# Attention on one core: maxima over 1,024 columns, exponentials of 512, and value products of four heads in two column halves

**Profiler page.** How to read it: one execution, slowest core, us unless ns; L and a number is a source line. 1 busy time by engine, 2 the same in 40 slices (tenths; PEclk the granted TensorE clock), 3 DMA queues, 4 the chain that set the end, 5 groups by cost and what they waited for, 6 DMA issues and landing times. The chain is left out here.

```text
span 5342.5 us, 106807 instructions
## 1 busy us (share of the span) xinstructions
PE 4699.4 (88%) x33390; PEld 2897.7 (54%) x33390; DVE 3979.5 (74%) x9003; ACT 2336.7 (44%) x6484; POOL 1351.1 (25%) x1984
## 2 busy tenths in 40 slices
PE   4888988988888988988888988985679999999799
PEld 3566666666666666666666666664512222222345
DVE  5788888888888888888888888885577776676333
ACT  0444454444444454444444444442125454455221
POOL 0233333333333333333333333332100000000111
PEclk6899999999999999999999999997779999999899
DMA  2000000000000000000000000000010000000000
GB/s 68 16 19 11 18 16 11 18 11 18 18 11 18 15 15 16 11 18 15 15 18 11 18 17 11 18 11 17 15 25 12 13 12 13 13 12 7 36 8 8
DMA packets 122939, 87.08 MB, mean 16 GB/s; under 512 B 49201, under 2 KB 115761, under 8 KB 122434
## 3 DMA queue, kind: packets, MB, share of 16 engines
q1 hardware_dynamic: 122818, 85.54, 5.6%
HBM read 41.82 MB, written 6.03 MB: 9 GB/s over the span
## 5 line engine op out<-in xcount | busy, mean ns | idle before, releaser
L1757 DVE TENSOR_REDUCE half_max<-m_ps 128x1 f32<-128x512 f32 x1024 | 688.9, 688 | 287.6 <-PE m_ps L1594 285.2
L975 DVE SCALAR_TENSOR_TENSOR conv<-raw,taps,conv 128x256 f32<-128x256 f32 x1536 | 757.2, 539 | 0.0
L1690 ACT ACTIVATE probs<-s_ps 128x1024 f32<-128x1024 f32 x512 | 496.6, 1021 | 520.7 <-PE s_ps L1607 518.9
L520 PE MATMUL bank<-h_in,w_qkv 128*128 128x256 f32 x2048 | 581.2, 407 | 11.0 <-DMA h_in<-h_res 11.0
L1625 PE MATMUL pv_ps<-probs,v_unit 128*32 128x512 f32 x2048 | 522.9, 606 | 0.4 <-ACT probs L1690 0.4
L1594 PE MATMUL m_ps<-k_rows,q_rows 96*128 96x512 bf16 x1024 | 409.4, 400 | 41.0 <-DMA k_rows<-ones_row 28.9
L988 DVE COPY_PREDICATED z_neg<-block_masks_sb,bank 128x512 f32<-128x512 int32 x512 | 375.1, 733 | 63.0 <-PE bank L541 62.5
L880 ACT ACTIVATE r_blk<-bank 32x128 f32<-32x128 f32 x1536 | 406.3, 265 | 13.6
L520 PEld LDWEIGHTS bank<-h_in,w_qkv 128*128 128x128 f32 x2048 | 349.6, 190 | 107.1 <-issue 62.3
L1150 POOL TENSOR_TENSOR squares<-qkv 128x512 f32<-128x512 f32 x128 | 138.7, 1084 | 1019.6 <-DVE qkv L980 1019.6
L876 ACT ACTIVATE r_cmp<-bank 128x128 f32<-128x128 f32 x512 | 141.4, 276 | 548.1 <-PE bank L555 548.1
(11 more groups left out here) (264 smaller groups left out, 9611.2 us busy)
## 6 DMA issues: line engine op xcount, KB each, us to landing
h_in<-h_res SPq DMA_DIRECT2D x128, 256.0 KB, 2.5
q_rows<-qk_rows SPq DMA_DIRECT2D x288, 32.0 KB
w_qkv<-in_L_attn_W_qkvz SPq DMA_DIRECT2D x16, 512.0 KB, 4.0
w_z<-in_L_attn_W_qkvz SPq DMA_DIRECT2D x16, 256.0 KB, 2.9
w_out<-in_L_attn_W_out SPq DMA_DIRECT2D x16, 256.0 KB, 3.1
wmod<-in_L_wmod SPq DMA_DIRECT2D x2, 1536.0 KB, 8.1
qk_rows<-qk_parts SPq DMA_DIRECT2D x16, 192.0 KB, 2.2
k_rows<-qk_rows SPq DMA_DIRECT2D x144, 16.0 KB
```

What stands on the lines that cost most here:

```text
L520: mm = pe.matmul(out, w_qkv[:, k, ct * P:(ct + 1) * P], h_in[p][:, k].rearrange("p b t -> p (b t)"), start=(k == 0), stop=(k == KT - 1))
L975: dve.scalar_tensor_tensor(dst, src, w, dst, ALU.mult, ALU.add).then_inc(dve_conv, 1)
L1690: act.activation(probs[slot % 2][:, 2 * pair:2 * pair + 2, :].rearrange("p h q -> p (h q)"), s_ps[pair][:], ACT.Exp, scale=float(HD) ** -0 ...
L1757: dve.tensor_reduce(half_max[:, n // 32, n // 2 % 16, n % 2:n % 2 + 1], m_ps[n % 2][:], AX.X, ALU.max).then_inc(red, 1)
```

**Old kernel.**

- median of 3 runs: 5,338.84 us (5,336.63 to 5,349.26)
- the profiled execution: 5,344.29 us, span 5,342.5 us
- busy over the span: TensorE 88%, VectorE 74%, ScalarE 44%, GpSimd 25%
- maxima of 128x512, L1757: x1024, 688.9 us busy, mean 688 ns
- exponentials of 128x1024, L1690: x512, 496.6 us busy, mean 1,021 ns
- value products, L1625: x2048, 522.9 us busy, mean 606 ns
- score products for the maxima, L1594: x1024, 409.4 us busy, mean 400 ns
- score products, L1607: x1024, 307.1 us busy, mean 382 ns

**Computes.**

```python
NH, NG = (32, 8); HD = 8
q, k, v = h @ Wq + bq, h @ Wk + bk, h @ Wv + bv
k, v = jnp.repeat(k, 4, axis=1), jnp.repeat(v, 4, axis=1)
scores = jnp.einsum('bhqd,bhkd->bhqk', q, k) / jnp.sqrt(HD)
probs = jax.nn.softmax(scores, axis=-1)
out = jnp.einsum('bhqk,bhkd->bhqd', probs, v)
```

**Patch.** The scores for the maxima go to two PSUM tiles of 1,024 columns instead of 512: two products fill one, and one VectorE reduction reads all 1,024 columns straight into `row_max`. The joining of two halves and its semaphore are gone. The transposed scores go to two tiles of 512 columns instead of 1,024, one head each, and ScalarE takes exponentials of 512 columns. The value products, before two heads of 512 columns and then the other two, become four heads of 256 query columns and then four heads of the other 256, with the third score product between. Small VectorE work moves to other places of the loop.

```diff
-        s_ps = [... psum_tensor(f"s_ps{k}", [P, 1024], F32) for k in range(2)]
-        m_ps = [... psum_tensor(f"m_ps{k}", [P, 512], F32) for k in range(2)]
+        s_ps = [... psum_tensor(f"s_ps{k}", [P, 512], F32) for k in range(2)]
+        m_ps = [... psum_tensor(f"m_ps{k}", [P, T], F32) for k in range(2)]
...
-                        pe.wait_ge(red, 64 * u + n - 1)
-                    pe.matmul(m_ps[n % 2][:], q_rows[p][0:DATA, hq, h, qt * P:(qt + 1) * P],
-                              k_rows[p][0:DATA, hf * 512:(hf + 1) * 512], start=True, stop=True).then_inc(mm_m, 1)
+                        pe.wait_ge(red, 32 * u + t - 1)
+                    for hf in range(T // 512):
+                        mm = pe.matmul(m_ps[t % 2][:, hf * 512:(hf + 1) * 512], q_rows[p][0:DATA, hq, h, qt * P:(qt + 1) * P],
+                                       k_rows[p][0:DATA, hf * 512:(hf + 1) * 512], start=True, stop=True)
+                    mm.then_inc(mm_m, 1)
...
-                        pe.wait_ge(exp, 2 * SLOTS * (u - 1) + 2 * slot + pair - 1)
-                    for hh in range(2):
-                        mm = pe.matmul(s_ps[pair][:, hh * 512:(hh + 1) * 512], k_rows[p1][:, kc * P:(kc + 1) * P],
-                                       q_rows[p1][:, hq, 2 * pair + hh, :], start=True, stop=True)
-                    mm.then_inc(mm_s, 1)
+                        pe.wait_ge(exp, 4 * SLOTS * (u - 1) + 4 * slot + h - 1)
+                    pe.matmul(s_ps[h % 2][:], k_rows[p1][:, kc * P:(kc + 1) * P],
+                              q_rows[p1][:, hq, h, :], start=True, stop=True).then_inc(mm_s, 1)
...
-                    for h in (2 * pair, 2 * pair + 1):
-                        mm = pe.matmul(pv_ps[32 * h:32 * h + 32, :], v_unit[buf][:, kc, :], probs[slot % 2][:, h, :],
-                                       start=(kc == 0), stop=(kc == KC - 1))
+                    side = slice(256 * part, 256 * (part + 1))
+                    for h in range(4):
+                        mm = pe.matmul(pv_ps[32 * h:32 * h + 32, side], v_unit[buf][:, kc, :], probs[slot % 2][:, h, side],
+                                       start=(kc == 0 and part == 0), stop=(kc == KC - 1), skip_group_check=True)
...
                 for slot in range(SLOTS):
-                    maximum(4 * slot)
+                    maximum(2 * slot)
                     scores(slot, 0)
-                    maximum(4 * slot + 1)
                     scores(slot, 1)
-                    maximum(4 * slot + 2)
                     attend(slot, 0)
-                    maximum(4 * slot + 3)
+                    scores(slot, 2)
                     attend(slot, 1)
+                    scores(slot, 3)
+                    maximum(2 * slot + 1)
...
-                        for pair in range(2):
-                            act.wait_ge(mm_s, 2 * n + pair + 1)
-                            act.activation(probs[slot % 2][:, 2 * pair:2 * pair + 2, :].rearrange("p h q -> p (h q)"), s_ps[pair][:],
+                        for h in range(4):
+                            act.wait_ge(mm_s, 4 * n + h + 1)
+                            act.activation(probs[slot % 2][:, h, :], s_ps[h % 2][:],
                                            ACT.Exp, scale=float(HD) ** -0.5).then_inc(exp, 1)
...
-                        dve.tensor_reduce(half_max[:, n // 32, n // 2 % 16, n % 2:n % 2 + 1], m_ps[n % 2][:], AX.X, ALU.max).then_inc(red, 1)
+                        dve.tensor_reduce(row_max[hq][:, t % 16:t % 16 + 1], m_ps[t % 2][:], AX.X, ALU.max).then_inc(red, 1)
```

More of the change, by code:

```diff
@@ L1497, in attention_phase @@
         ones_row = sb("ones_row", [PARTS, T], BF16)
-        half_max = sb("half_max", [P, QH, 16, 2])
         row_max = [sb(f"row_max{h}", [P, 16]) for h in range(QH)]
@@ L1504, in attention_phase @@
         rden = sb("rden", [P, 16])
-        s_ps = [ctx.enter_context(nc.psum_tensor(f"s_ps{k}", [P, 1024], F32)) for k in range(2)]
-        m_ps = [ctx.enter_context(nc.psum_tensor(f"m_ps{k}", [P, 512], F32)) for k in range(2)]
+        s_ps = [ctx.enter_context(nc.psum_tensor(f"s_ps{k}", [P, 512], F32)) for k in range(2)]
+        m_ps = [ctx.enter_context(nc.psum_tensor(f"m_ps{k}", [P, T], F32)) for k in range(2)]
         pv_ps = ctx.enter_context(nc.psum_tensor("pv_ps", [P, 512], F32))
@@ L1510, in attention_phase @@
         ld_m = [[sem(f"at_ldm{p}_{h}") for h in range(QH)] for p in range(BUF)]
-        init, mm_m, red, rmax, mx_t, nmax, mm_s, exp, mm_pv, o_sb, o_tr, den, att, vcp, ld_one = (
-            sem("at_" + n) for n in ("init", "mm_m", "red", "rmax", "mx_t", "nmax", "mm_s", "exp", "mm_pv", "o_sb", "o_tr",
+        init, mm_m, red, mx_t, nmax, mm_s, exp, mm_pv, o_sb, o_tr, den, att, vcp, ld_one = (
+            sem("at_" + n) for n in ("init", "mm_m", "red", "mx_t", "nmax", "mm_s", "exp", "mm_pv", "o_sb", "o_tr",
                                      "den", "att", "vcp", "ld_one"))
@@ L1535, in load @@
                 if not first:
-                    sp.wait_ge(mm_s, (u - (BUF - 1)) * 2 * SLOTS)
+                    sp.wait_ge(mm_s, (u - (BUF - 1)) * 4 * SLOTS)
                 for j in range(PARTS):
@@ L1583, in body, with maximum, scores @@
                 p1, p2 = (p - 1) % BUF, (p - 2) % BUF
-                def maximum(n):
+                def maximum(t):
                     if not cur:
                         return
-                    t, hf = n // 2, n % 2
                     hq, h, qt = t // 16, t // 4 % 4, t % 4
-                    if prev or n >= 2:
-                        pe.wait_ge(red, 64 * u + n - 1)
-                    pe.matmul(m_ps[n % 2][:], q_rows[p][0:DATA, hq, h, qt * P:(qt + 1) * P],
-                              k_rows[p][0:DATA, hf * 512:(hf + 1) * 512], start=True, stop=True).then_inc(mm_m, 1)
-                def scores(slot, pair):
+                    if prev or t >= 2:
+                        pe.wait_ge(red, 32 * u + t - 1)
[3 more added lines that the diff above has]
+                    mm.then_inc(mm_m, 1)
+                def scores(slot, h):
                     if not prev:
@@ L1600, in scores, with attend @@
                     hq, kc = slot // KC, slot % KC
-                    if kc == 0 and pair == 0:
+                    if kc == 0 and h == 0:
                         pe.wait_ge(ld_m[p1][hq], 48 * cycle(u - 1))
-                    if prev2 or slot > 0:
-                        pe.wait_ge(exp, 2 * SLOTS * (u - 1) + 2 * slot + pair - 1)
-                    for hh in range(2):
-                        mm = pe.matmul(s_ps[pair][:, hh * 512:(hh + 1) * 512], k_rows[p1][:, kc * P:(kc + 1) * P],
-                                       q_rows[p1][:, hq, 2 * pair + hh, :], start=True, stop=True)
-                    mm.then_inc(mm_s, 1)
-                def attend(slot, pair):
+                    if prev2 or slot > 0 or h > 1:
+                        pe.wait_ge(exp, 4 * SLOTS * (u - 1) + 4 * slot + h - 1)
+                    pe.matmul(s_ps[h % 2][:], k_rows[p1][:, kc * P:(kc + 1) * P],
+                              q_rows[p1][:, hq, h, :], start=True, stop=True).then_inc(mm_s, 1)
+                def attend(slot, part):
                     v, buf, there = (u - 1, p1, prev) if slot > 0 else (u - 2, p2, prev2)
@@ L1617, in attend @@
                     hq, kc = slot // KC, slot % KC
-                    if pair == 0:
-                        pe.wait_ge(exp, 2 * SLOTS * v + 2 * slot + 2)
+                    if part == 0:
+                        pe.wait_ge(exp, 4 * SLOTS * v + 4 * slot + 4)
                         pe.wait_ge(vcp, v + 1)
@@ L1623, in attend @@
                             pe.wait_ge(o_sb, QH * v + hq)
-                    for h in (2 * pair, 2 * pair + 1):
-                        mm = pe.matmul(pv_ps[32 * h:32 * h + 32, :], v_unit[buf][:, kc, :], probs[slot % 2][:, h, :],
-                                       start=(kc == 0), stop=(kc == KC - 1))
-                    if pair == 1:
+                    side = slice(256 * part, 256 * (part + 1))
+                    for h in range(4):
+                        mm = pe.matmul(pv_ps[32 * h:32 * h + 32, side], v_unit[buf][:, kc, :], probs[slot % 2][:, h, side],
+                                       start=(kc == 0 and part == 0), stop=(kc == KC - 1), skip_group_check=True)
+                    if part == 1:
                         mm.then_inc(mm_pv, 1)
                 def turn_max(v, hq):
-                    pe.wait_ge(rmax, QH * v + hq + 1)
+                    pe.wait_ge(red, 32 * v + 16 * (hq + 1))
                     pe.transpose(t_ps[0:16, 0:P], row_max[hq][:], ident).then_inc(mx_t, 1)
@@ L1726, in output @@
                         ins.then_inc(att, 1)
[L1728 to L1735, removed]
                 def split_max(v, hq, buf, part):
@@ L1752, in split_max @@
                         dve.tensor_tensor(neg_max[hq][:], neg_max[hq][:], max_part[k - 1][hq][:], ALU.subtract).then_inc(nmax, 1)
-                for n in range(4 * SLOTS):
```

(17 more changed lines are left out.)

**After the run.**

| | before | after |
|---|---|---|
| median | 5,337.74 us (5,336.44 to 5,349.26, 4 runs) | 5,156.43 us (5,148.95 to 5,159.59, 4 runs) |
| the profiled execution | | 5,148.95 us, span 5,147.2 us |

A forecast was written before the change was run, and what follows sets the result against it. TensorE was taken to set attention's pace, with VectorE (2.7 us) and ScalarE (2.4) fitting under a 3.19 us slot. Saving 182 to 202 us over 240 slots plus some 10 at the ends gave 5,140 us, 8 in 10 between 5,095 and 5,205.

The forecast's parts named there:

- four heads cost what two do: Value products in attention: four 32-column groups let next work start after 0.36 us, two after 0.35, at 128 columns.
- 1.64 ns a column: Value products: two heads go from 0.35 to 0.98 us between 128 and 512 columns, giving 0.56 us at 256.
- the cut to 256 columns: Value products regrouped as four heads on 256 columns, twice: 0.56 us each instead of 0.98, saving 0.84 a slot.
- The way to the other side: Value products: four groups not together, 0.98 us a half, plus about 0.12 us a slot of waits: 5,368 us; slower 0.05.
- The wait on the first exponential: Third score product, with two buffers of 512, waits for the first exponential: up to 0.08 us a slot taken off.
- The ends: First and last attention units, without scores or without maxima, were to give some 10 us more saving.
- 0.84 x 240: Full attention slots: 0.76 to 0.84 us saved in each of 240, 182 to 202 us in all.
- 4.03 and 3.19 us a slot: Attention slot: 4.03 us before, from 350 / 347 x 4; about 3.19 left after saving 0.84.

**Why the prediction was right, and where single terms were off.**

**The main cause.** The value products of four heads go to four separate groups of 32 array columns, and next to each other they run at the same time: four take as long as two (0.99 and 0.98 us on 512 columns). In the kernel before they came in two pairs with a full-width product for the maxima between them, and each pair took 0.98 us although two of the four column groups had no work. In the kernel after, all four heads are next to each other in each half, and a half of 256 columns takes 0.57 us. That is 2 x 0.41 = 0.82 us less in a slot, and the slot went from 3.91 or 3.92 us to 3.08. Two runs show that this is all of the gain. The new grouping alone, with everything else as before, took 5,153.84 us (ratio 0.9641); everything else of the change without the new grouping took 5,361.54 us (ratio 1.0033). The changed kernel has 5,156.43 us (ratio 0.9654).

**The step "four heads cost what two do" held.** It was read from products on 128 columns in another stage, 0.35 us for two column groups and 0.36 for four, and carried to 256 columns with 1.64 ns a column: 0.56 us forecast, 0.57 measured.

**What the step left unsaid: the neighbour, not the column count, was the key.** The forecast took the cut to 256 columns as the means. With the kernel before and only the product for the maxima moved from between the pairs to behind them, all four heads on the full 512 columns took 0.99 us together, and the kernel 5,164.19 us (ratio 0.9664). The trace of before shows the same in its last unit, which computes no maxima, so that nothing stands between the pairs:

```profile
4930.28 1.07 PE L1625 MATMUL pv_ps<-probs,v_unit 128*32 128x512 f32 x8
4931.28 1.33 PE L1607 MATMUL s_ps<-q_rows,k_rows 99*128 99x512 bf16 x4
```

Eight instructions, four heads of 512 columns, are through after 1.00 us, while two heads with a product behind them took 0.98 us in the same trace. The Trainium skill, TensorEngine Tiling (Array Packing), Key Properties, says that tiles operate in parallel and that changing the tiling mode drains the engine. By the first statement four adjacent heads cost what two cost, and the trace agrees (1.00 against 0.98 us). By the second a full-width product between the pairs ends the overlap, and the runs agree (two times 0.98 us apart, 0.99 us together). How long such a drain is by itself no run here isolates. Nor do the runs say which property of the product between ends the overlap: in every run it is at once full-width and bfloat16, and the value products are float32.

**The way to the other side did not come, and its price was about right.** It was that the four groups do not run together at 256 columns, so that each half costs 0.98 us again and the kernel takes 5,368 us. A half took 0.57 us. The changed kernel with two heads on 512 columns put back in each group, 0.98 and 0.99 us each, took 5,361.54 us.

**Nor did the larger maxima and finer exponentials change the pace of the full slots.** Over the whole span before, TensorE's weight loads for the maxima stood idle for 431.8 us until a reduction ended, and that looked like a limit; but the products themselves followed each other without a gap, so these waits were hidden behind running products. With the value products as before and all else changed, the full slots took 960.6 us against 959.2. That kernel is 19 us slower all the same: its last unit took 60.2 us against 36.7, and its first unit gave 8.2 of that back.

**The wait on the first exponential was over-sized.** Up to 0.08 us a slot was taken off for the third score product; in the slot of the timeline it starts 0.57 us after the first half, as the product after the second half does, so it waits for nothing.

**The ends were wrong in sign.** Some 10 us were forecast from the first and last units. The first unit, which has maxima only, gave 8.2 us (first maximum to first value product 51.3 us before, 43.1 after). The last unit, which has score and value products only, took 10.5 us more (last maximum to last value product 36.7 us before, 47.2 after). Its timeline after:

```profile
4729.97 1.68 ACT L1689 ACTIVATE probs<-s_ps 128x512 f32<-128x512 f32 x3 [0.29 <-PE s_ps L1606]
...
4730.62 0.39 PE L1606 MATMUL s_ps<-q_rows,k_rows 99*128 99x512 bf16 x1 [0.47 <-ACT probs L1689]
4730.94 0.64 PE L1624 MATMUL pv_ps<-probs,v_unit 128*32 128x256 f32 x8
4731.52 0.39 PE L1606 MATMUL s_ps<-q_rows,k_rows 99*128 99x512 bf16 x1
4731.84 0.64 PE L1624 MATMUL pv_ps<-probs,v_unit 128*32 128x256 f32 x8
4732.41 0.60 PE L1606 MATMUL s_ps<-q_rows,k_rows 99*128 99x512 bf16 x2
4733.49 0.39 PE L1606 MATMUL s_ps<-q_rows,k_rows 99*128 99x512 bf16 x1 [0.47 <-ACT probs L1689]
4733.81 0.64 PE L1624 MATMUL pv_ps<-probs,v_unit 128*32 128x256 f32 x8
```

Here a score product does wait, 0.47 us in each of these slots, and no products for the maxima fill the time. It is not the third but the second: it stands right before the first value half (4730.62), and it starts when the exponential of the slot before's fourth head, the first of the three in ScalarE's row (4729.97, 0.60 us), has freed its tile of 512 columns. The third (4731.52) does not wait here either. A slot is 4733.81 - 4730.94 = 2.87 us. With exponentials of 1,024 and larger tiles the last unit stays short also with four heads in halves: the run with the new grouping alone needed 36.6 us for it. With the small tiles and the two halves adjacent it was 47.9 us. So the smaller score tiles, not the grouping, are what lengthens it.

**The full slots gave 187.6 us, where 0.84 x 240 is 201.6.** From the first value product to the last maximum lie 959.2 us before and 771.6 after. A slot of the timelines saved what was forecast (3.91 or 3.92 to 3.08 us), and about 8 of the missing 14 us lie at the turns of the three-unit loop, described below. The forecast's 4.03 and 3.19 us a slot are averages with the turns and transposes in; measured that way they are 959.2 / 240 = 4.00 and 771.6 / 240 = 3.22. The three parts, 187.6 + 8.2 - 10.5, are 185 us of the 195 us between the two profiled executions; 7.8 more lie ahead of attention, in stages that are unchanged, where the first maximum came between 3,901.1 and 3,912.3 us in the six traces. Between the medians lie 181 us, where 5,338.84 - 5,140 = 199 were forecast: the slots gave what they should, 182 to 202, and the ends account for most of the miss.

**What stays of the change besides the grouping.** Against the kernel with the grouping alone it brings nothing that these runs can tell. The score product between the halves even costs: with it moved behind them, the two halves ran as one group of 1.00 us, the slot fell from 3.08 to 2.89 us and the kernel took 5,110.83 us (ratio 0.9563). A group has about 0.57 - 256 x 0.00164 = 0.15 us of its own, and the product before it takes 0.32 instead of about 0.22 us; both are paid once less. That would be 0.25 us; the slot gave 0.19, since a score product now waits a little for an exponential. 0.19 x 240 = 46 us is also what lies between 5,156.43 and 5,110.83 us. The kernel before with the pairs made adjacent has the same single group of 0.99 us in a slot of 3.14, and in it a product for the maxima waits 0.29 us for one of two buffers of 512 columns. So the larger maxima seem to be worth something once TensorE's own work is short enough; the two kernels differ in the exponentials and the order too, and no run changes the maxima alone.

**What to carry to other kernels.**

Before packing products into column groups of TensorE, look at what stands next to them: here products in separate groups shared time only when they stood next to each other, and one full-width product between them made two groups at full price. Price a group as a fixed part plus columns from two rows of different length, and count groups in a slot, not heads. Look also at the first and last turns of a pipelined loop, where one engine's work is missing: waits that are hidden in the middle show there.

**What was not expected of the hardware.**

The units run in a loop whose body holds three of them, and it turns back three times. At each turn TensorE stands idle, and behind all three turns of the kernel after, and two of three of the kernel before, its granted clock fell to half. The timeline after, at one turn:

```profile
4350.29 0.60 PE L1593 MATMUL m_ps<-k_rows,q_rows 96*128 96x512 bf16 x2
4353.64 1.03 PE L1593 MATMUL m_ps<-k_rows,q_rows 96*128 96x512 bf16 x2 [2.74 <-issue]
4354.46 1.06 PE L1606 MATMUL s_ps<-q_rows,k_rows 99*128 99x512 bf16 x2
4355.45 1.08 PE L1624 MATMUL pv_ps<-probs,v_unit 128*32 128x256 f32 x8
4356.46 0.61 PE L1606 MATMUL s_ps<-q_rows,k_rows 99*128 99x512 bf16 x1
```

After 2.74 us of idle the same half of value products takes 1.01 us instead of 0.57. The clock by windows of the kernel after (window, its us, busy us of PE, PEld, DVE, ACT and POOL with instruction counts, granted clock, share of DMA, GB/s):

```profile
4352.00:4354.00 2.00, 0.36 (x1) 0.13 (x2) 0.15 (x1) 0.00 (x0) 0.00 (x0) 0.67 0.06 12
4354.00:4356.00 2.00, 2.00 (x12) 0.50 (x10) 1.23 (x1) 0.87 (x2) 0.00 (x0) 0.50 0.00 0
4356.00:4358.00 2.00, 2.00 (x17) 0.31 (x9) 0.00 (x0) 0.81 (x2) 0.00 (x0) 0.50 0.00 0
4358.00:4360.00 2.00, 2.00 (x10) 0.78 (x7) 0.48 (x1) 1.08 (x2) 0.72 (x1) 0.63 0.00 0
4360.00:4362.00 2.00, 2.00 (x20) 0.52 (x19) 1.87 (x2) 1.68 (x3) 0.00 (x0) 1.00 0.00 0
...
4180.00:4200.00 20.00, 17.02 (x124) 5.46 (x116) 13.68 (x20) 11.29 (x20) 0.00 (x0) 0.89 0.02 4
4200.00:4220.00 20.00, 20.00 (x149) 6.69 (x148) 14.21 (x20) 13.75 (x25) 0.72 (x1) 0.94 0.01 1
4340.00:4360.00 20.00, 17.26 (x112) 5.14 (x112) 11.52 (x17) 11.14 (x20) 0.72 (x1) 0.83 0.02 4
4500.00:4520.00 20.00, 16.89 (x111) 5.04 (x111) 11.31 (x15) 11.09 (x20) 0.72 (x1) 0.83 0.02 4
```

And of the kernel before:

```profile
4460.00:4480.00 20.00, 18.09 (x70) 4.32 (x70) 11.54 (x20) 9.09 (x11) 0.72 (x1) 0.91 0.01 4
4660.00:4680.00 20.00, 18.11 (x70) 4.41 (x70) 11.69 (x24) 8.87 (x10) 0.72 (x1) 0.91 0.01 4
```

0.50 is 1.2 GHz, 1.00 is 2.4. The missing shares add up to 20 x (0.11 + 0.06 + 0.17 + 0.17) = 10.2 us after and 20 x (0.09 + 0.09) = 3.6 us before. The idle time before TensorE's products that the view of waits puts down to "issue" is 8.8 us after and 5.5 before. The two do not simply add, because after the change the clock falls while TensorE is still idle (in the window from 4,352 it is 0.67, with TensorE busy 0.36 us). The starts of the value products tell it directly: the slots at the three turns are together 17.1 us longer than 3.08 us each after, and 9.2 us longer than 3.91 us each before, so the change loses about 8 us at the turns. One turn of the kernel before, at 4,275 us, had 1.73 us of idle and no fall; its other two had 1.91 and 1.89 us and fell. The Trainium skill, TensorE: Matmul & The Clock Gate, Part 1, says that recent activity decides between the two levels and that an idle engine goes to the lower one; the traces agree, with 0.50 after 2.74 us of idle. Why the engine stops at the turn at all is open. In the 7 us around it (4,349 to 4,356) the trace has five packets, all on the two instruction queues, so loading of code is likely; no run here tests that.
